# Gated cross-attention and expert block on eight cores: values weighed per head instead of keys, a new tail of the attention, and a new order

## The chip, the cores and the metric

One Trainium2 chip, all 8 of its cores. Each core computes 128 of the 1024 output tokens (half of one of the 4 batches) and nothing is exchanged. The metric is the device time in microseconds (us) of the slowest core; lower is better.

## The reference

```
x = x + tanh(g_xattn) * xattn(ctx, layernorm(x))
x = x + tanh(g_ffn)   * ffn(layernorm(x))

xattn: xn = LN(ctx), ln = LN(latents)            # 256 context and 256 latent tokens, 128 channels
       q = ln @ Wq / 8 ; k, v = [rope(xn @ Wk); ln @ Wk], [xn; ln] @ Wv     # 8 heads of 64
       out = softmax(q k^T) v ; return out @ Wo
ffn:   routed = top-2 of softmax(z @ Wr + br), renormalised
       sum over 8 experts e of routed[e] * (relu(z @ W1[e] + b1[e]) @ W2[e] + b2[e])   # 128 -> 512 -> 128
```

## The kernel before

All queues are written out by hand: each engine has one list of calls, and semaphores tie them together. There is no loop over tokens; a core's 128 own tokens are one tile, and the 512 key tokens (256 of context, 256 latents) are four.

1. Loads (`SP`), all on one queue in the order of use: tokens, small tables, keys' and queries' weights per pair of heads (`qk`), the rope table, `wvo_raw` (Wv transposed and Wo in one piece of 512 KB), eight experts (`w12`), `b2`.
2. TensorE runs dummy bf16 products (`keep_warm`), turns the normalised tokens (`ctx_tr`, `lat_tr`), projects keys and queries per pair, and turns the keys' tokens back into rows (`keys_to_tokens`).
3. Rope: VectorE multiplies the projected keys by the table (`rope_products`), GpSimd moves the rotated half over partitions in four copies and adds it (`turn_keys`), for pairs 1, 2, 3. Pair 0 needs none of this: its queries exist in a turned form too.
4. Scores (`scores`): two heads of a pair as two products of 64 rows of the array each, 512 columns. VectorE takes the maximum, ScalarE the exponential with its sum. TensorE turns the probabilities (`transpose_probs`).
5. In place of values the kernel weighs the normalised tokens themselves (`weigh_keys`), and multiplies by Wv Wo of the head (`w_vo`, made once by `value_output_products` and scaled with the gate). For the precision each operand is split in two float32r parts (`pt_hi`, `pt_lo`, `keys_hi`, `keys_lo`), and a product is three (`three`, lines 272 to 274). Softmax's 1/sum is applied per head when `add_head` adds the head's result (`project_out`) to one of two running sums; the token itself is in the even one.
6. The second normalisation: the two sums and minus the mean are turned and summed in PSUM (lines 462 to 466) and ScalarE copies the result (`centred_t`). VectorE meanwhile works out 1/std in a chain of small steps (`z_step`), which TensorE spreads over the partitions (line 473, below: the wide product). Experts 0 to 2 (`EARLY`) are projected from the tokens that are centred and not yet scaled, and scaled afterwards by VectorE (`scale_early`).
7. Experts: 4 products up and 4 down for each, ScalarE applies relu, VectorE sums with the routing weights. GpSimd sums `b2`.

A float32 product is two records on TensorE in the profile, a transposition or a bf16 or float32r product is one.

Of the kernel before, what the change touches and what calls it, by code (L numbers as in the profile page):

```python
# [11 lines left out]
P = 128  # L12
ALU = mybir.AluOpType
# [39 lines left out]
def flamingo_kernel(nc, dims, tokens_in, small_in, rope_in, qk_in, wvo_in, b2_in, w12_in, out):  # L53
# [10 lines left out]
    with ExitStack() as ctx:  # L64
# [21 lines left out]
        wvo_raw = sb("wvo_raw", [P, NP, 2, D])  # L86
# [11 lines left out]
        keys_hi = sb("keys_hi", [P, KT, D], F32R)  # L98
        keys_lo = sb("keys_lo", [P, KT, D], F32R)
# [3 lines left out]
        w_vo = sb("w_vo", [P, NH, D])  # L103
# [9 lines left out]
        pt_hi = sb("pt_hi", [P, NP, KT, 2, P], F32R)  # L113
        pt_lo = sb("pt_lo", [P, NP, KT, 2, P], F32R)
        u_t = sb("u_t", [P, NP, 2, P])

        acc_even = sb("acc_even", [P, D])
        acc_odd = sb("acc_odd", [P, D])
# [5 lines left out]
        z_sums = sb("z_sums", [P, 2])  # L124
        z_neg_mean = sb("z_neg_mean", [P, 1])
# [7 lines left out]
        EARLY = 3  # L133
# [17 lines left out]
        HIGH_ORDER = (0, 1, 3, 2, 4, 5, 7, 6)  # L151
        banks = [bank(f"bank{n}") for n in range(8)]

        ctx_turn_banks = [banks[7], banks[6]]
        lat_turn_banks = [banks[3], banks[2]]
        key_ctx_banks = [banks[6], banks[0], banks[2], banks[6]]
        key_lat_banks = [banks[3], banks[4], banks[5], banks[1]]
        query_banks = [banks[4], banks[1], banks[7], banks[0]]
        keys_bank = banks[5]
        vo_banks = [banks[1], banks[2]]  # L160
        score_banks = [banks[3], banks[4], banks[0], banks[7], banks[3], banks[7], banks[2], banks[1]]
        turn_banks = [banks[6], banks[4], banks[6], banks[5], banks[5], banks[7], banks[3], banks[5]]
        u_banks = [banks[4], banks[0], banks[7], banks[6]]
        y_banks = [banks[2], banks[3], banks[4], banks[1], banks[7], banks[3], banks[2], banks[4]]

        warm_bank, centred_bank, wide_bank, logit_bank = banks[6], banks[5], banks[7], banks[4]
        up_banks = [banks[6], banks[0], banks[1], banks[2]]
        down_banks = [banks[3], centred_bank, logit_bank]

        ld_ctx, ld_x, ld_small, ld_rope, ld_wvo, ld_b2 = (sem(f"ld_{n}") for n in ("ctx", "x", "small", "rope", "wvo", "b2"))  # L170
        ld_qk = [sem(f"ld_qk{p}") for p in range(NP)]
        ones_ok = sem("ones_ok")
        turned_ok = sem("turned_ok")
        shifted_ok = sem("shifted_ok")
        turn_added = sem("turn_added")
# [8 lines left out]
        keys_tok_tr = sem("keys_tok_tr")  # L184
        keys_hi_ok = sem("keys_hi_ok")
        keys_lo_ok = sem("keys_lo_ok")
# [12 lines left out]
        vo_mm = sem("vo_mm")  # L199
        vo_ok = [sem("vo_even_ok"), sem("vo_odd_ok")]  # L200
        sim_ok = [sem(f"sim_ok{n}") for n in range(NP)]
        max_ok = [sem(f"max_ok{n}") for n in range(NH)]
        exp_ok = [sem(f"exp_ok{n}") for n in range(NH)]
        sums_ok = sem("sums_ok")
        trp_ok = [sem(f"trp_ok{n}") for n in range(NH)]
        pt_hi_ok = sem("pt_hi_ok")
        pt_lo_ok = [sem(f"pt_lo_ok{n}") for n in range(NH)]
        u_mm = [sem(f"u_mm{n}") for n in range(NP)]
        u_ok = [sem(f"u_ok{n}") for n in range(NH)]
        y_mm = [sem(f"y_mm{n}") for n in range(NH)]  # L210
        even_added, odd_added = sem("even_added"), sem("odd_added")
        head_scale_ok = [sem(f"head_scale_ok{n}") for n in range(NP)]
# [20 lines left out]
        Z_STEPS = 6 + ROOT_STEPS - 1  # L233
# [14 lines left out]
        def _(sp):  # L248
# [8 lines left out]
            sp.dma_start(wvo_raw[:], wvo_in).then_inc(ld_wvo, 16)  # L257
# [9 lines left out]
        def _(pe):  # L267
            T = nc.tensor

            def three(dst, lhs, rhs, start, stop):  # L270

                T.matmul(dst, lhs[0], rhs[0], start=start, stop=False)  # L272
                T.matmul(dst, lhs[0], rhs[1], start=False, stop=False)  # L273
                return T.matmul(dst, lhs[1], rhs[0], start=False, stop=stop)  # L274
# [18 lines left out]
            def project_queries(p):  # L293
                pe.wait_ge(ld_qk[p], 16)
                pe.wait_ge(lat_t_ok, 1)
                if p == 0:
                    pe.wait_ge(turned_ok, 1)
# [4 lines left out]
            def keys_to_tokens(part):  # L302
                pe.wait_ge(lat_t_ok if part else ctx_t_ok, QT)
                for kt in range(part * QT, (part + 1) * QT):
                    last = T.transpose(keys_bank[:, tile(kt)], keys_t[:, tile(kt)], ident)
                last.then_inc(keys_tok_tr, 1)

            def scores(p):
# [3 lines left out]
                if p:  # L312
                    pe.wait_ge(turn_added, p)
# [11 lines left out]
            def value_output_products():  # L325
                pe.wait_ge(ld_wvo, 16)
                for p in range(NP):
                    for c in range(2):
# [9 lines left out]
            def weigh_keys(p):  # L338
                pe.wait_ge(keys_lo_ok, 1)
                for h in (2 * p, 2 * p + 1):  # L340
                    pe.wait_ge(pt_lo_ok[h], 1)
# [566 lines left out]
```

## Time and profile before

| | us |
|---|---|
| median of 3 runs | 50.83 (50.65 to 51.27) |
| the profiled execution's own time | 50.94 |
| its span on the slowest core (core 1) | 49.1 |
| spans of the eight cores | 47.8 to 49.1 |

The span goes from the first to the last instruction of a core; the time contains 1.84 us around it. All cores ran at the full granted TensorE clock. PE and PEld are TensorE's products and its weight loads, DVE is VectorE, ACT ScalarE, POOL GpSimd, SP the queue that issues the loads.

### The profile page before, as it was taken

The page shows a single profiled execution, that of the slowest core. Times are in us where ns is not written, and L with a number is a line of the kernel's source. Part 1 is how long each engine was busy: PE and PEld are TensorE (multiplying, and loading weights), DVE is VectorE, ACT ScalarE, POOL GpSimd, SP SyncE. Part 2 cuts the span into 40 slices and gives each one's busy share as a digit, 9 for nine tenths or more (in the row PEclk, how much of TensorE's full clock was granted, in tenths as well). Part 3 has the DMA queues.
Part 4 walks back from the last instruction along what each step waited for, and adds up shares of the span by engine and source line. Part 5 has one row for each costly group of instructions (what it writes and reads, how often), then busy time and mean ns, then how long its engine had stood idle before and what let it go on. Part 6 is the DMA issues. An engine that isn't in the chain of part 4 may idle for free.

```text
span 49.1 us, 1035 instructions; the slowest of 8 cores (47.8 to 49.1 us)
## 1 busy us (share of the span) xinstructions
PE 45.1 (92%) x343; PEld 39.0 (79%) x343; DVE 31.9 (65%) x101; ACT 27.3 (56%) x80; POOL 12.4 (25%) x27
## 2 busy tenths in 40 slices
PE   1999979999999989999999999999999999999900
PEld 1777859796778713999999988799999999999800
DVE  0049751399699899969779528865998862214520
ACT  3804099072059996699992330200699999548000
POOL 4200200048998870000000000000000089980000
PEclk9999999999999999999999999999999999999999
DMA  0388788989999979999820000000000000000001
GB/s 0 88 215 99 79 133 190 406 313 347 287 293 297 327 267 357 353 357 360 317 90 0 0 0 13 0 0 0 0 0 0 0 0 0 0 0 0 0 0 53
DMA packets 2740, 6.44 MB, mean 131 GB/s; under 512 B 432, under 2 KB 1328, under 8 KB 2736
## 3 DMA queue, kind: packets, MB, share of 16 engines
q1 hardware_dynamic: 2736, 6.39, 43.7%
q8 instruction: 2, 0.03, 0.3%
q14 instruction: 2, 0.02, 0.2%
HBM read 6.32 MB, written 0.07 MB: 130 GB/s over the span
## 4 chain that ended last, share of the span: by engine, by line
PE 58%; POOL 14%; DMA 13%; SPq 4%; issue 3%; DVE 2%; POOLq 0%; DVEq 0%
PE bank L370 15%; PE bank L384 15%; DMA rope<-in_rope 13%; POOL k_shifted L837 10%; PE bank L335 6%; POOL k_all L839 4%; PE bank L351 4%; PE bank L272 4%; PE bank L274 4%; PE bank L273 4%; PE bank L315 2%; DVE k_parts L596 1%; PE bank L356 1%; SPq L253 1%; SPq L252 1%
## 5 line engine op out<-in xcount | busy, mean ns | idle before, releaser
L384 PE MATMUL bank<-w,hidden 128*128 128x128 f32 x64 | 8.0, 275 | 0.0
L384 PEld LDWEIGHTS bank<-w,hidden 128*128 128x128 f32 x64 | 7.5, 192 | 0.0
L854 POOL TENSOR_TENSOR b_parts<-b,r_w 128x1024 f32<-128x1024 f32 x1 | 1.9, 1896 | 21.3 <-DVE r_w L805 21.3
L515 ACT ACTIVATE probs<-bank,neg_max 128x512 f32<-128x512 f32 x8 | 5.5, 687 | 3.2 <-DVE neg_max L600 3.2
L356 PE MATMUL bank<-warm 128*128 128x256 bf16 x30 | 6.1, 376 | 1.1 <-POOL warm L825 1.1
L534 ACT ACTIVATE hidden<-bank,small 128x128 f32<-128x128 f32 x20 | 5.5, 364 | 1.3 <-PE bank L384 1.3
L837 POOL COPY k_shifted<-k_parts 32x256 f32<-32x256 f32 x12 | 4.7, 393 | 5.2 <-DVE k_parts L596 4.5
L611 DVE TENSOR_TENSOR pt_lo<-bank,pt_hi 128x512 fp32r<-128x512 f32 x8 | 5.4, 685 | 0.7 <-ACT pt_hi L520 0.6
L356 PEld LDWEIGHTS bank<-warm 128*128 128x128 bf16 x30 | 3.9, 134 | 2.3 <-POOL warm L825 1.1
L600 DVE TENSOR_REDUCE neg_max<-bank 128x1 f32<-128x512 f32 x8 | 5.2, 682 | 0.5 <-PE bank L323 0.4
L534 ACT ACTIVATE hidden<-up_scaled,small 128x128 f32<-128x128 f32 x12 | 3.7, 388 | 3.2 <-DVE up_scaled L742 3.2
L814 DVE SCALAR_TENSOR_TENSOR y_acc<-bank,r_w,y_acc 128x128 f32<-128x128 f32 x7 | 2.5, 351 | 4.4 <-PE bank L384 4.2
L370 PE MATMUL bank<-z_t,w 128*128 128x128 f32 x40 | 5.3, 275 | 0.0
L520 ACT ACTIVATE pt_hi<-bank 128x512 fp32r<-128x512 f32 x8 | 4.8, 605 | 0.4 <-PE bank L335 0.4
L370 PEld LDWEIGHTS bank<-z_t,w 128*128 128x128 f32 x40 | 4.9, 192 | 0.0
L272 PE MATMUL bank<-pt_hi,keys_hi 128*128 128x256 f32 x16 | 4.8, 303 | 0.0
L274 PE MATMUL bank<-pt_hi,keys_lo 128*128 128x256 f32 x16 | 4.5, 282 | 0.0
L273 PE MATMUL bank<-pt_lo,keys_hi 128*128 128x256 f32 x16 | 4.5, 281 | 0.0
L335 PEld LDWEIGHTS bank<-ident,probs 128*128 128x128 f32 x32 | 3.6, 141 | 0.9 <-issue 0.8
L335 PE MATMUL bank<-ident,probs 128*128 128x128 f32 x32 | 4.2, 274 | 0.0
L315 PE MATMUL bank<-k_all,queries 64*128 64x512 f32 x12 | 3.4, 631 | 0.2 <-POOL k_all L839 0.2
L524 ACT ACTIVATE u_t<-bank 128x128 f32<-128x128 f32 x8 | 1.9, 280 | 2.4 <-PE bank L274 2.3
(113 smaller groups left out, 81.1 us busy)
## 6 DMA issues: line engine op xcount, KB each, us to landing
w<-in_w SPq DMA_DIRECT2D x8, 512.0 KB, 12.0
qk<-in_qk SPq DMA_DIRECT2D x4, 128.0 KB, 5.7
wvo_raw<-in_wvo SPq DMA_DIRECT2D x1, 512.0 KB, 6.9
b<-in_b SPq DMA_DIRECT2D x1, 512.0 KB, 15.6
tokens<-in_tokens SPq DMA_DIRECT2D x2, 128.0 KB, 2.2
rope<-in_rope SPq DMA_DIRECT2D x1, 256.0 KB, 6.4
out_x<-y_acc SPq DMA_DIRECT2D x1, 64.0 KB, 1.6
small<-in_small SPq DMA_DIRECT2D x1, 31.0 KB, 3.4
```

The lines of the kernel that those rows point to most:

```text
L272: T.matmul(dst, lhs[0], rhs[0], start=start, stop=False)
L273: T.matmul(dst, lhs[0], rhs[1], start=False, stop=False)
L274: return T.matmul(dst, lhs[1], rhs[0], start=False, stop=stop)
L335: last = T.transpose(turn_banks[h][:, tile(kt)], probs[:, h, tile(kt)], ident)
L356: T.matmul(dst[:, tile(0, 2)].rearrange("p (t q) -> p t q", q=P), warm[:], warm[:].rearrange("p (t q) -> p t q", t=1).broadcast_to([P, 2, ...
L370: last = T.matmul(up_banks[e % len(up_banks)][:, tile(t)], w12[:, e, tile(t)], (centred_t if e < EARLY else z_t)[:], start=True, stop=True)
L384: last = T.matmul(down_banks[e % len(down_banks)][:, 0:D], hidden[:, e % HIDDEN, t, :], w12[:, e, H + t * D:H + (t + 1) * D], start=t == 0 ...
L515: A.activation(probs[:, h, :], score_banks[h][:], ACT.Exp, bias=neg_max[:, h:h + 1], accum_out=sums[:, h:h + 1]).then_inc(exp_ok[h], 1)
L534: A.activation(hidden[:, e % HIDDEN, t, :], up_scaled[:, e, t, :] if e < EARLY else up_banks[e % len(up_banks)][:, tile(t)], ACT.Relu, bia ...
L600: V.tensor_reduce(neg_max[:, h:h + 1], score_banks[h][:], AX.X, ALU.max, negate=True).then_inc(max_ok[h], 1)
L611: V.tensor_tensor(pt_lo[:, h // 2, :, h % 2, :], turn_banks[h][:].rearrange("p (k q) -> p k q", k=KT), pt_hi[:, h // 2, :, h % 2, :], ALU. ...
L837: G.tensor_copy(k_shifted[own, p, :], k_parts[other, p, 1, :]).then_inc(shifted_ok, 1)
```

## The change

- Values are projected after all: four products of 128x512 (`project_values`), copied out by `head_values`. `keys_to_tokens`, the float32r splits and `value_output_products` go.
- `scaled_probs` multiplies the probabilities by 1/sum before they are turned (on POOL for heads 1, 2, 3, 7, on ACT for 0, 4, on DVE for 5, 6), and 1/sum is worked out per head.
- `weigh_values` multiplies turned probabilities by values in float32: 4 token tiles by 2 heads, each product 64 columns of the array wide, the even head into partitions 0 to 63 of a bank, the odd one into 64 to 127.
- Wo is applied once per pair, with the sum over pairs in PSUM, and twice: `project_tokens` gives the tokens' rows, `project_centred` gives them turned and centred, with Wo less its row means (`wo_sums`, `centre_wo`) and the token less its mean (`centre_own`, `turn_own`). `add_head` and the three turning products go.
- GpSimd's additions for pairs 1 and 3 go to VectorE (`add_shifted`).
- `wvo_raw` comes as two loads of 256 KB, `wv` and `wo`. Four experts are projected early instead of three.
- Bank assignments and the order on every engine are new.

```diff
-        EARLY = 3
+        EARLY = 4
...
-            sp.dma_start(wvo_raw[:], wvo_in).then_inc(ld_wvo, 16)
+            sp.dma_start(wv[:], wv_in).then_inc(ld_wv, 16)
+            sp.dma_start(wo[:], wo_in).then_inc(ld_wo, 16)
...
-            def value_output_products():
...
+            def project_values(kt):
+                pe.wait_ge(ld_wv, 16)
+                if kt < QT:
+                    pe.wait_ge(ctx_t_ok, kt + 1)
+                else:
+                    pe.wait_ge(lat_t_ok, kt - QT + 1)
...
-                pe.wait_ge(exp_ok[h], 1)
+                pe.wait_ge(probs_ok[h], 1)
...
+            def weigh_values(p):
+                pair = (2 * p, 2 * p + 1)
                 for kt in range(KT):
+                    pe.wait_ge(v_ok[kt], 1)
+                for h in pair:
+                    pe.wait_ge(turned_ok[h], 1)
+                for kt in range(KT):
+                    for h in pair:
+                        last = T.matmul(out_banks[p][rows(h), 0:P], values[:, kt, HEAD_DIM * h:HEAD_DIM * (h + 1)], turned[:, h, kt, :],
+                                        start=kt == 0, stop=kt == KT - 1)
+                last.then_inc(o_mm[p], 1)
+            def turn_own():
+                pe.wait_ge(own_centred_ok, 1)
+                T.matmul(centred_bank[:, 0:P], own_centred[:], ident, start=True, stop=False)
+            def project_centred(p):
+                pe.wait_ge(wo_centred_ok, 1)
+                pe.wait_ge(o_ok[p], 1)
+                done = T.matmul(centred_bank[:, 0:P], wo_centred[:, p, :], o_t[:, p, :], start=False, stop=p == NP - 1)
+                if p == NP - 1:
+                    done.then_inc(centred_tr, 1)
+            def project_tokens(p):
+                pe.wait_ge(ld_wo, 16)
+                pe.wait_ge(o_ok[p], 1)
+                done = T.matmul(token_bank[:, 0:D], o_t[:, p, :], wo[:, p, :], start=p == 0, stop=p == NP - 1)
+                if p == NP - 1:
+                    done.then_inc(tokens_mm, 1)
...
-            keys_to_tokens(0)
             project_context(0)
             project_queries(0)
+            pe.wait_ge(lat_t_ok, 2)
...
+            project_centred(1)
+            transpose_probs(6)
...
+            weigh_values(2)
+            weigh_values(3)
+            project_tokens(0)
+            project_centred(2)
+            project_tokens(1)
+            project_centred(3)
+            project_tokens(2)
+            project_tokens(3)
...
-                if e + 3 < E:
-                    expert_up(e + 3)
+                if e + EARLY < E:
+                    expert_up(e + EARLY)
...
+            def head_values(kt):
+                act.wait_ge(v_mm[kt], 1)
+                A.activation(values[:, kt, :], value_banks[kt][:], ACT.Copy).then_inc(v_ok[kt], 1)
...
+            def scaled_probs(h):
+                act.wait_ge(exp_ok[h], 1)
+                act.wait_ge(head_scale_ok, SCALE_ORDER.index(h) + 1)
+                A.activation(probs[:, h, :], probs[:, h, :], ACT.Copy, scale=head_scale[:, h:h + 1]).then_inc(probs_ok[h], 1)
...
+            def head_outputs(p):
+                act.wait_ge(gates_ok, 1)
+                act.wait_ge(o_mm[p], 1)
+                A.activation(o_t[:, p, :], out_banks[p][:, 0:P], ACT.Copy, scale=tanh_gates[:, 0:1]).then_inc(o_ok[p], 1)
...
+            def wo_sums():
+                dve.wait_ge(ld_wo, 16)
+                V.tensor_reduce(wo_sum[:], wo[:], AX.X, ALU.add).then_inc(wo_sum_ok, 1)
...
-            dve.wait_ge(even_added, NP)
-            dve.wait_ge(odd_added, NP)
-            step(V.tensor_scalar(z_neg_mean[:], z_sums[:, 0:1], z_sums[:, 1:2], -1.0 / D, ALU.add, ALU.mult))
-            step(V.tensor_tensor(x_acc[:], acc_even[:], acc_odd[:], ALU.add))
+            dve.wait_ge(tokens_mm, 1)
+            step(V.tensor_tensor(x_acc[:], token_bank[:, 0:D], tokens[:, OWN, :], ALU.add))
...
-            scale_early(2)
+            for e in range(2, EARLY):
+                scale_early(e)
...
+            def add_shifted(p):
+                pool.wait_ge(shifted_ok[p], 4)
+                G.tensor_tensor(k_all[:, p, CONTEXT], k_parts[:, p, 0, :], k_shifted[:, p, :], ALU.add).then_inc(turn_added[p], 1)
+            def centre_wo():
+                pool.wait_ge(wo_sum_ok, 1)
+                G.tensor_scalar(wo_mean[:], wo_sum[:], 1.0 / D, None, ALU.mult).then_inc(wo_mean_ok, 1)
+                pool.wait_ge(wo_mean_ok, 1)
+                G.tensor_tensor(wo_centred[:], wo[:], wo_mean[:].rearrange("p (n o) -> p n o", o=1).broadcast_to([P, NP, D]), ALU.subtract).then_inc(wo_centred_ok, 1)
+            def centre_own():
+                pool.wait_ge(moments_ok[1], QT)
+            turn_query()
+            pool.wait_ge(q_turned_ok, 1)
+            shift_keys(1)
+            pool.wait_ge(shifted_ok[1], 4)
+            shift_keys(2)
+            add_shifted(2)
+            pool.wait_ge(turn_added[2], 1)
+            shift_keys(3)
+            pool.wait_ge(shifted_ok[3], 4)
+            scaled_probs(1)
+            scaled_probs(2)
+            scaled_probs(3)
+            centre_own()
+            centre_wo()
+            scaled_probs(7)
```

TensorE's queue from the first scores on, before (L315 is `scores`, L329 the product of Wv and Wo, L291 `project_latents`, L335 `transpose_probs`, L272 to L274 `weigh_keys`):

```order
L323 MATMUL bank<-k_parts,queries 128x256 x2
L315 MATMUL bank<-k_all,queries 128x512 x2
L329 MATMUL bank<-wvo_raw 128x128 x8
L291 MATMUL bank<-keys_t,qk 128x256
L335 MATMUL bank<-ident,probs 128x128 x8
L291 MATMUL bank<-keys_t,qk 128x256
L315 MATMUL bank<-k_all,queries 128x512 x4
L335 MATMUL bank<-ident,probs 128x128 x8
L272 MATMUL bank<-pt_hi,keys_hi 128x256
```

and now (L299 `scores`, L315 `project_values`, L320 `transpose_probs`, L281 `project_latents`, L331 `weigh_values`, L337 `turn_own`):

```order
L307 MATMUL bank<-k_parts,queries 128x256 x2
L299 MATMUL bank<-k_all,queries 128x512 x4
L315 MATMUL bank<-wv,keys_t 128x512 x3
L320 MATMUL bank<-ident,probs 128x128 x4
L281 MATMUL bank<-keys_t,qk 128x256
L320 MATMUL bank<-ident,probs 128x128 x12
L299 MATMUL bank<-k_all,queries 128x512 x2
L331 MATMUL bank<-turned,values 64x128 x16
L337 MATMUL bank<-ident,own_centred 128x128
```

The scores of pair 3 stand behind three value products and four heads' transpositions; those of pair 2 directly follow pair 1's.

TensorE's queue at the end of the attention, before (L351 `project_out`, L462 to L466 the three turning products, L370 `expert_up`, L473 the wide product):

```order
L274 MATMUL bank<-pt_hi,keys_lo 128x256
L351 MATMUL bank<-w_vo,u_t 128x128 x4
L356 MATMUL bank<-warm 128x256 x3
L462 MATMUL bank<-ident,acc_even 128x128
L464 MATMUL bank<-ident,acc_odd 128x128
L466 MATMUL bank<-ident,z_neg_mean 128x128
L356 MATMUL bank<-warm 128x256 x3
L370 MATMUL bank<-centred_t,w 128x128 x6
L473 MATMUL bank<-ident,z_rstd 128x128
```

and now (L349 `project_tokens`, L342 `project_centred`, L465 the wide product):

```order
L331 MATMUL bank<-turned,values 64x128 x16
L349 MATMUL bank<-wo,o_t 128x128
L342 MATMUL bank<-o_t,wo_centred 128x128
L349 MATMUL bank<-wo,o_t 128x128
L342 MATMUL bank<-o_t,wo_centred 128x128
L349 MATMUL bank<-wo,o_t 128x128 x2
L356 MATMUL bank<-warm 128x256 x3
L370 MATMUL bank<-centred_t,w 128x128 x6
L465 MATMUL bank<-ident,z_rstd 128x128
```

The turned sum is now complete two products ahead of the tokens' rows, from which the chain of 1/std starts.

## Rows read from the trace of the kernel before

**Rows 1.** Spans and granted TensorE clock of the cores.
```profile
core 1: 49.1 us, clock 1.000
...
core 7: 47.8 us, clock 1.000
```
**Rows 2.** The page's first part: busy time of each engine and its share.
```profile
PE 45.1 (92%) x343; PEld 39.0 (79%) x343; DVE 31.9 (65%) x101; ACT 27.3 (56%) x80; POOL 12.4 (25%) x27
```
**Rows 3.** Chain of waits in order of time: start, length, what.
```profile
3.11 6.36 DMA rope<-in_rope
...
9.56 0.70 DVE k_parts L596
...
18.32 1.13 PE bank L315 x4
...
20.47 0.12 PE bank L272
...
21.90 0.87 PE bank L335 x8
...
28.89 0.44 PE bank L351 x4
...
31.33 0.33 PE bank L356 x3
...
35.98 0.89 PE bank L384 x8
```
**Rows 4.** Timeline of PE: start, length, engine, line, count, idle before.
```profile
8.37 0.60 PE L284 MATMUL bank<-keys_t,qk 128*128 128x256 f32 x2
8.80 0.27 PE L277 MATMUL bank<-warm 128*128 128x256 bf16 x1
...
10.11 0.27 PE L277 MATMUL bank<-warm 128*128 128x256 bf16 x1
...
14.03 1.09 PE L329 MATMUL bank<-wvo_raw 64*128 64x128 f32 x16
15.04 0.70 PE L291 MATMUL bank<-keys_t,qk 128*128 128x256 f32 x2
...
18.32 1.13 PE L315 MATMUL bank<-k_all,queries 64*128 64x512 f32 x4 [0.21 <-POOL k_all L839]
19.38 1.09 PE L335 MATMUL bank<-ident,probs 128*128 128x128 f32 x8
...
33.14 0.39 PE L473 MATMUL bank<-ident,z_rstd 128*128 128x128 f32 x2
```
**Rows 5.** Issues of `qk` 2 and 3 and of `wvo_raw`; DMA to landing of `qk`, of `wvo_raw`.
```profile
3.58 0.90 SPq L256 DMA_DIRECT2D qk<-in_qk  x2
...
4.52 0.44 SPq L257 DMA_DIRECT2D wvo_raw<-in_wvo  x1
...
DMA to landing us min/median/max: 3.4/5.7/6.4
...
DMA to landing us min/median/max: 6.9/6.9/6.9
```
**Rows 6.** Timeline of DVE at the second normalisation.
```profile
30.71 0.28 DVE L750 TENSOR_TENSOR x_acc<-acc_even,acc_odd 128x128 f32<-128x128 f32 x1
...
32.52 0.35 DVE L657 SCALAR_TENSOR_TENSOR z_rstd<-z_q,z_rstd 128x1 f32<-128x1 f32 x2
```
**Rows 7.** Groups by form on POOL.
```profile
L837 POOL COPY k_shifted<-k_parts 32x256 f32<-32x256 f32 x12 | 4.7, 393 | 5.2 <-DVE k_parts L596 4.5
...
L858 POOL TENSOR_TENSOR b_parts<-b_parts 128x512 f32<-128x512 f32 x1 | 1.3, 1264 | 0.1
```
**Rows 8.** Groups by line: the softmax stage on ACT and DVE.
```profile
L515 ACT ACTIVATE probs<-bank,neg_max 128x512 f32<-128x512 f32 x8 | 5.5, 687 | 3.2 <-DVE neg_max L600 3.2
...
L600 DVE TENSOR_REDUCE neg_max<-bank 128x1 f32<-128x512 f32 x8 | 5.2, 682 | 0.5 <-PE bank L323 0.4
...
L520 ACT ACTIVATE pt_hi<-bank 128x512 fp32r<-128x512 f32 x8 | 4.8, 605 | 0.4 <-PE bank L335 0.4
```

More of the change, by code:

```diff
@@ L85, in flamingo_kernel @@
         qk = [qk_tile[:, p] for p in range(NP)]
-        wvo_raw = sb("wvo_raw", [P, NP, 2, D])
+        wv = sb("wv", [P, INNER])
+        wo = sb("wo", [P, NP, D])
         b2 = sb("b2", [P, E, D])
@@ L112, in flamingo_kernel @@
         tanh_gates = sb("tanh_gates", [P, 2])
[L113 to L118, printed above, removed]
+        turned = sb("turned", [P, NH, KT, P])
+        o_t = sb("o_t", [P, NP, P])
         x_acc = sb("x_acc", [P, D])
@@ L168, in flamingo_kernel @@
-        down_banks = [banks[3], centred_bank, logit_bank]
-        ld_ctx, ld_x, ld_small, ld_rope, ld_wvo, ld_b2 = (sem(f"ld_{n}") for n in ("ctx", "x", "small", "rope", "wvo", "b2"))
+        MAX_ORDER = (1, 0, 2, 3, 4, 5, 7, 6)
+        SCALE_ORDER = (1, 2, 0, 3, 4, 5, 7, 6)
+        ctx_turn_banks = [banks[0], banks[6]]
+        lat_turn_banks = [banks[7], banks[1]]
+        key_ctx_banks = [banks[5], banks[6], banks[6], banks[5]]
+        key_lat_banks = [banks[3], banks[0], banks[1], banks[0]]
@@ L171, in flamingo_kernel @@
+        up_banks = [banks[2], banks[3], banks[4], banks[5]]
+        down_banks = [banks[6], centred_bank, logit_bank]
+        ld_ctx, ld_x, ld_small, ld_rope, ld_wv, ld_wo, ld_b2 = (sem(f"ld_{n}") for n in ("ctx", "x", "small", "rope", "wv", "wo", "b2"))
         ld_qk = [sem(f"ld_qk{p}") for p in range(NP)]
         ones_ok = sem("ones_ok")
-        turned_ok = sem("turned_ok")
-        shifted_ok = sem("shifted_ok")
-        turn_added = sem("turn_added")
+        q_turned_ok = sem("q_turned_ok")
@@ L176, in flamingo_kernel @@
+        shifted_ok = {n: sem(f"shifted_ok{n}") for n in range(1, NP)}
+        turn_added = {n: sem(f"turn_added{n}") for n in range(1, NP)}
         ident_ok = sem("ident_ok")
@@ L323, in scores @@
                     T.matmul(sims[:, CONTEXT], queries[rows(c), 0, :], k_parts[rows(c), p, 1, :], start=False, stop=True).then_inc(sim_ok[p], 1)
-            def value_output_products():
-                pe.wait_ge(ld_wvo, 16)
-                for p in range(NP):
-                    for c in range(2):
-                        last = T.matmul(vo_banks[c][:, tile(p)], wvo_raw[rows(c), p, 0, :], wvo_raw[rows(c), p, 1, :], start=True, stop=True)
-                last.then_inc(vo_mm, 1)
+            def project_values(kt):
[4 more added lines that the diff above has]
+                    pe.wait_ge(lat_t_ok, kt - QT + 1)
+                T.matmul(value_banks[kt][:], keys_t[:, tile(kt)], wv[:], start=True, stop=True).then_inc(v_mm[kt], 1)
             def transpose_probs(h):
-                pe.wait_ge(exp_ok[h], 1)
+                pe.wait_ge(probs_ok[h], 1)
                 for kt in range(KT):
@@ L465, in _ @@
-            pe.wait_ge(z_step, 1)
-            T.matmul(centred_bank[:, 0:P], z_neg_mean[:].broadcast_to([P, P]), ident, start=False, stop=True).then_inc(centred_tr, 1)
+            scores(2)
+            pe.wait_ge(rope_ok[3], 1)
+            project_values(3)
+            pe.wait_ge(exp_ok[1], 1)
+            project_values(1)
+            pe.wait_ge(exp_ok[2], 1)
+            project_values(0)
+            transpose_probs(1)
+            pe.wait_ge(exp_ok[3], 1)
+            project_latents(3)
@@ new lines, in _ @@
+            pe.wait_ge(exp_ok[0], 1)
+            transpose_probs(2)
+            pe.wait_ge(v_ok[1], 1)
+            transpose_probs(3)
+            pe.wait_ge(exp_ok[4], 1)
+            transpose_probs(0)
+            pe.wait_ge(exp_ok[5], 1)
+            pe.wait_ge(turned_ok[2], 1)
+            scores(3)
+            weigh_values(1)
+            weigh_values(0)
+            turn_own()
+            transpose_probs(4)
+            project_centred(0)
+            pe.wait_ge(o_ok[1], 1)
+            transpose_probs(5)
```

330 lines of the change are left out of this document (116 added, 214 removed).

## The prediction

> **What bounds the kernel now.** I read the cores first: all run at the full clock, and their spans lie between 47.8 and 49.1 us, so the slowest one is 1.3 us behind the fastest [rows 1]. The page's busy shares come next: TensorE is busy for 92% of the span, VectorE for 65%, ScalarE for 56% [rows 2]. That alone does not say that TensorE ends the kernel, so the third view is the chain of waits. Up to 18.3 us it runs through the rope table's load, VectorE's product with it and GpSimd's shifts; from 18.32 us to the end it is TensorE alone [rows 3]. Before 18.3 TensorE has work too and waits for the chain for only 0.21 us when the scores of pair 3 come up [rows 4]. So the kernel is bound by TensorE's queue from about 10 us on, and a change to the attention is worth what it takes from or adds to that queue between there and the wide product at 33.14 us. Behind the wide product stand the same 58 products in both versions (ups and downs of the experts, those of 1 begun before it), so the rest of the span keeps its length unless something there comes late.
>
> **Prices on TensorE.** Four 128x128 float32 products take 0.89 us [rows 3], 0.22 each. One of 256 columns takes 0.43 (8.37 to 8.80), so one of 512 takes 0.86. A transposition is one record and takes 0.11. A float32r triple of `weigh_keys` takes 12 records in 1.43 us per pair (20.47 to 21.90) [rows 3]. Products that use half of the array's rows go two at a time: eight of them, 16 records, take 1.01 us from start to the next product, and eight full ones would take 1.78 [rows 4]. The 0.12 us over half of 1.78 is the change back to the full array; between the scores of pair 3 and the transpositions it is 1.06 less 0.90, so 0.16. I take 0.14 per change.
>
> **What goes from that stretch.** The Wv Wo products 1.01 us; `weigh_keys` 4 x 1.43 = 5.72; four of the eight `project_out` 4 x 0.22 = 0.88; the other four, with the waits between them, three dummy products and the three turning products, the whole of 28.89 to 31.33, 2.44 [rows 3]; the wait for GpSimd 0.21. Together 10.26 us.
>
> **What comes.**
> - Four value products of 512 columns: 4 x 0.86 = 3.44.
> - `weigh_values`: 32 products that use half of the array's columns. No row of before shows such a product. From below it is bounded by the half-row products, two at a time: 8 in 0.89, so 3.56 us for the four pairs. From above by full products one after the other: 32 x 0.2225 = 7.12. I take the lower end, since the two heads of each step lie in different halves and alternate in the queue just as the half-row ones do, which is the nearest row [rows 4]; 7.12 stays as a rival.
> - Nine full products (the token, four of `project_centred`, four of `project_tokens`): 9 x 0.2225 = 2.00.
> - Changes between the full and a divided array: 4 before, 7 after (in and out for the scores of pairs 0 to 2, in for pair 3, over to columns, out, in, out), 3 x 0.14 = 0.42. Between nothing and 0.2 each they are worth 0 to 0.6.
> - A wait ahead of the wide product. The last `project_tokens` starts the chain of 1/std. Its result is visible 0.44 us after its start, then VectorE needs from the start of `x_acc` to the end of `z_rstd` 32.87 less 30.71 = 2.16 us [rows 6], and 0.05 for the semaphore: 2.65. TensorE meanwhile has that product 0.22, three dummies 0.33 and six expert products 1.34: 1.89. It waits 0.76 us. In before the wait was for `centred_t`, inside the stretch that I removed or kept alike; here `centred_t` comes in time, as it is complete two products earlier.
>
> The sum is 10.18 us.
>
> **The start.** Before, this stretch begins with the projection of pair 2 at 10.11 [rows 4], behind two transpositions. After it begins with pair 2's queries, when `qk` of pair 2 has landed, 3.58 + 6.4 = 9.98 us [rows 5]: 0.1 us earlier. Rope's first product ends at 10.26 and is wanted at 9.98 + 0.22 + 0.43 + 0.22 = 10.85, so the rope load has 0.6 us of slack, and GpSimd has more: pair 3's shifted keys are wanted only behind the values.
>
> Net: 10.18 - 10.26 - 0.1 = -0.18 us. The wide product starts at 32.96 instead of 33.14.
>
> **What lies beside it.**
> - ScalarE: eight exponentials as before, and ten copies or scalings of 512 columns (three values, five turned, two scaled) in place of nine such copies and eight small ones. One takes 0.6 us [rows 8], so this is 0.6 us more, less the eight small ones; no step of TensorE stands directly behind them except at pair 0, with about 0.6 us in hand. The table load of tanh moves to a place where ScalarE waits for the first maximum.
> - VectorE loses eight subtractions of 512 columns and the eight additions of `add_head`, and gets four copies and two scalings of 512: it is freer than before. `wo_sums` waits for the second half of what was `wvo_raw`, landed at 4.52 + 6.9 = 11.4 [rows 5], wanted at about 12.9.
> - The values need `wv` at 9.98 + 0.22 + 0.43 + 0.22 + 0.11 + 0.43 = 11.4 us. It is the first half of a load that landed at 11.4, so on this core it costs nothing; on a core where that load is later it can cost 0.3.
> - GpSimd scales four heads. No row shows this form. From below, a copy of 256 columns takes 0.39 and one of 512 at most twice that, 0.8; from above an addition of 512 takes 1.26 [rows 7]. The first three are wanted between 19 and 20.5 us and start at about 17.2: 3 x 0.8 ends at 19.6, in time, 3 x 1.26 ends at 21.0 and would hold TensorE for some 0.5 us. It is one input and one output as the copy is, so I take the lower end and keep +0.5.
> - Around the last pair, from the scores of pair 3 to `turned` of head 7, the path is 1.13 (scores) [rows 3], 0.68 (first maximum), 1.37 (two exponentials) [rows 8], an estimated 0.8 for reading the sum, 1/sum and the semaphores between, 0.3 to 0.7 for the scaling, 1.1 for two heads turned and 0.7 for the copy: 6.1 to 6.5 us. TensorE's own work between is 0.9 + 0.14 (scores), 1.78 + 0.28 (two pairs weighed), 0.67 (three full products), 1.8 (four heads turned), 0.14 + 0.89 (pair 2 weighed), 6.6 in all. It hides, just; with GpSimd's upper price it costs 0.3.
> - A fourth early expert adds one VectorE step of 512 columns, some 0.7 us, ahead of the routing weights. The first weighted sum has to be there before the fourth down stage, which starts 24 products (5.3 us) behind the first one at 35.98 [rows 3], at 41.3; I keep 0.2 for that.
>
> The profiled execution took 50.94 us, so the sum gives 50.76. The median of the runs shown is 50.83, 0.1 lower than that execution. With the small risks above (all of one sign) I forecast 50.8 us: no change that can be told, as about 2% (1.0 us) is what a measurement of this kernel can tell.
>
> **A rule of the skill at the largest term.** The half-row products of before run at twice the rate of full ones [rows 4]. For column halves the Trainium skill (TensorE: Matmul & The Clock Gate, "Why this matters for your kernels") states 2.38 times for three tiles, that is 0.79 of the ideal. As an estimate from that page, a pair would take 1.12 us instead of 0.89, the sum would be 0.9 us longer, and the time 51.7. No row of before decides between the two.
>
> **Rivals.**
> - *Column halves do not run together.* Against it: half-rows do. For it: the two heads of a step read the same 128 rows of SBUF with different moving data, which no product of before does. Every pair costs 1.78 instead of 0.89, +3.56, 54.3 us. It decides from 1.15 us per pair on; below that the time stays within 2%. This is the side of slower. Chance 0.12.
> - *Weight loads are not hidden.* Weight loads of full products go beside products now; if those of column halves did not, 64 loads of half width, 0.055 each (half of a record's 0.11), would be added: +3.5, 54.3 us. Chance 0.05. The same page of the Trainium skill ("Part 3: Packing small matmuls — row/col tiling") says that a load overlaps a running product only where the row group differs, which column halves do not; in before, full-array loads overlap all the same.
> - *A rate between.* About 1.1 us per pair: +0.9, 51.7 us. Chance 0.07.
> - *Lateness is absorbed.* The slowest core is 1.3 us behind the fastest, and its chain runs through the rope load. With 0.6 us of slack for rope, and if the queries' loads land early, its start gains 0.6; if the changes of the array cost nothing, 0.4 more: 50.76 - 1.0 = 49.7 us. Against it: on this core `qk` of pair 2 landed at 9.98, no earlier. Chance 0.12.
>
> **How the numbers follow.** The forecast has 0.64: 0.56 within 2%, 0.04 either side. The absorbed lateness adds 0.12 to faster; serial columns and bare loads 0.17 to slower; the rate between 0.04 to same and 0.03 to slower. Faster 0.16, same 0.60, slower 0.24. The range goes from 49.5 (the absorbed case and a little) to 52.4 (the rate between with GpSimd's 0.5 and the small risks); what is left out is chiefly the two cases at 54.3.
>
> **What would show it.** Right: 16 records of `weigh_values` take about 0.9 us; four value products 3.4 us; an idle time of about 0.8 us on TensorE ahead of the wide product, ended by VectorE's `z_rstd`, and hardly any other from 11 us on; the wide product near 33.0. Wrong: pairs of 1.8 us, TensorE waiting for `probs_ok` of a GpSimd head or for a copy of ScalarE, values waiting for `wv`, or a down stage that waits for the routing.

## The result, and the profile after

The changed kernel took 53.2 us (median of 5 runs, 53.0 to 53.31), the kernel before 50.76 beside it (median of 5). The ratio is 1.046, with a 95% interval of 1.040 to 1.052: slower by about 2.4 us, outside the predicted range of 49.5 to 52.4. Here and below, medians and ranges cover the executions in which no die ran at a lower clock; the ratios also leave out those more than 1.5% above the fastest of their kernel.

The page's first part, and of its fifth part the costliest groups that are new. TensorE's busy time is the same 45.1 us as before, but its share of the span is 89% where it was 92% [rows 2]: nothing was added to its work, it waits more. GpSimd went from 12.4 to 19.3 us.

```profile
PE 45.1 (89%) x340; PEld 35.7 (70%) x340; DVE 28.7 (56%) x94; ACT 27.5 (54%) x76; POOL 19.3 (38%) x32
...
L812 POOL TENSOR_SCALAR probs<-probs,head_scale 128x512 f32<-128x512 f32 x4 | 6.5, 1633 | 3.1 <-DVE head_scale L604 3.0
...
L331 PEld LDWEIGHTS bank<-turned,values 128*64 128x64 f32 x64 | 3.5, 137 | 1.0 <-issue 0.9
L331 PE MATMUL bank<-turned,values 128*64 128x128 f32 x64 | 4.0, 277 | 0.0
```

What TensorE waits for on the slowest core (core 6): in all, times, longest. The two lines left out are a wait for `warm` at the very start, which every version has, and 0.2 us for `normed`, also ahead of the attention.

```profile
PE bank L320 <- POOL probs L812: 1.6, 3, 0.9
...
PE bank L465 <- DVE z_rstd L639: 0.6, 1, 0.6
```

TensorE's timeline on that core, which answers to [rows 4]. L320 is `transpose_probs`, L315 `project_values`, L331 `weigh_values` of two pairs, L465 the wide product.

```profile
16.33 2.84 PE L315 MATMUL bank<-wv,keys_t 128*128 128x512 f32 x6
19.01 0.60 PE L320 MATMUL bank<-ident,probs 128*128 128x128 f32 x4
19.45 0.60 PE L281 MATMUL bank<-keys_t,qk 128*128 128x256 f32 x2
20.29 0.63 PE L320 MATMUL bank<-ident,probs 128*128 128x128 f32 x4 [0.24 <-POOL probs L812]
21.83 1.06 PE L320 MATMUL bank<-ident,probs 128*128 128x128 f32 x8 [0.91 <-POOL probs L812]
...
23.89 1.97 PE L331 MATMUL bank<-turned,values 128*64 128x128 f32 x32
25.78 0.49 PE L337 MATMUL bank<-ident,own_centred 128*128 128x128 f32 x2
...
27.43 0.60 PE L320 MATMUL bank<-ident,probs 128*128 128x128 f32 x4
28.46 0.66 PE L320 MATMUL bank<-ident,probs 128*128 128x128 f32 x4 [0.43 <-POOL probs L812]
29.04 2.04 PE L331 MATMUL bank<-turned,values 128*64 128x128 f32 x32
31.01 0.49 PE L349 MATMUL bank<-wo,o_t 128*128 128x128 f32 x2
...
32.78 1.50 PE L370 MATMUL bank<-centred_t,w 128*128 128x128 f32 x12
34.89 0.49 PE L465 MATMUL bank<-ident,z_rstd 128*128 128x128 f32 x2 [0.60 <-DVE z_rstd L639]
```

GpSimd's timeline beside it: three scalings in 4.65 us, 1.55 each, and the one of head 7 in 1.84.

```profile
17.04 4.65 POOL L812 TENSOR_SCALAR probs<-probs,head_scale 128x512 f32<-128x512 f32 x3
...
22.55 1.04 POOL L832 TENSOR_TENSOR wo_centred<-wo,wo_mean 128x512 f32<-128x512 f32 x1
26.57 1.84 POOL L812 TENSOR_SCALAR probs<-probs,head_scale 128x512 f32<-128x512 f32 x1 [2.98 <-DVE head_scale L604]
```

The chain of waits, which answers to [rows 3]. From 18.3 us on it was TensorE alone; now it runs twice over GpSimd.

```profile
18.58 3.11 POOL probs L812 x2
21.83 1.06 PE bank L320 x8
...
26.57 1.85 POOL probs L812
28.46 0.66 PE bank L320 x4
29.11 1.97 PE bank L331 x32
```

Three readings follow. The wide product starts at 34.89 us; it was forecast at 32.96 and stood at 33.14 before. From it to the start of the last VectorE step (`y_acc`) it is 13.7 us, and was 13.6 before, so the loss within the span lies ahead of it. And the three waits for GpSimd sum to 1.6 us.

That sum is too small, and the timeline says by how much. An idle time counts only from the modelled end of the last product, while in an unbroken row the next product starts before that end. So compare starts. The row 19.45 to 20.29 (0.84 us) holds two records of a projection, 0.43 in an unbroken row; 20.29 to 21.83 (1.54) holds four transpositions, 0.48 in an unbroken row; 27.43 to 28.46 (1.03) four more, the last ones ahead of head 7. The unbroken ones are in the profile of `e12_spread_again` below: 19.40 to 19.83, a third of 19.83 to 21.27, half of 26.00 to 26.97. The waits cost 0.41 + 1.06 + 0.55 = 2.0 us.

### The profile page after: what moved, and what is told of

It reads as the page before. It is cut to its first block, busy times and chain, and to the rows that moved or that the text cites. A ratio compares the mean times of both kernels' runs of the same rounds, so it can differ in the third digit from the quotient of the medians.

```text
span 50.9 us, 1029 instructions; the slowest of 8 cores (50.2 to 50.9 us)
## 1 busy us (share of the span) xinstructions
PE 45.1 (89%) x340; PEld 35.7 (70%) x340; DVE 28.7 (56%) x94; ACT 27.5 (54%) x76; POOL 19.3 (38%) x32
## 4 chain that ended last, share of the span: by engine, by line
PE 60%; DVE 15%; POOL 10%; DMA 7%; issue 2%; SPq 1%; DVEq 0%; POOLq 0%
PE bank L384 14%; PE bank L370 12%; POOL probs L812 10%; PE bank L331 8%; DMA tokens<-in_tokens 7%; DVE neg_max L600 6%; PE bank L274 4%; PE bank L320 3%; PE bank L281 3%; PE bank L289 2%; PE bank L349 2%; PE bank L299 2%; PE bank L315 2%; PE bank L303 1%; PE bank L267 1%
## 5 line engine op out<-in xcount | busy, mean ns | idle before, releaser
L812 POOL TENSOR_SCALAR probs<-probs,head_scale 128x512 f32<-128x512 f32 x4 | 6.5, 1633 | 3.1 <-DVE head_scale L604 3.0
L526 ACT ACTIVATE hidden<-up_scaled,small 128x128 f32<-128x128 f32 x16 | 4.9, 387 | 4.3 <-DVE up_scaled L719 4.3
L858 POOL TENSOR_TENSOR b_parts<-b,r_w 128x1024 f32<-128x1024 f32 x1 | 1.9, 1899 | 13.6 <-DVE r_w L781 13.6
L320 PE MATMUL bank<-ident,probs 128*128 128x128 f32 x32 | 4.7, 276 | 1.6 <-POOL probs L812 1.6
L320 PEld LDWEIGHTS bank<-ident,probs 128*128 128x128 f32 x32 | 3.6, 141 | 2.9 <-issue 1.9
L526 ACT ACTIVATE hidden<-bank,small 128x128 f32<-128x128 f32 x16 | 4.4, 372 | 1.3 <-PE bank L384 1.3
L613 DVE COPY turned<-bank 128x512 f32<-128x512 f32 x3 | 2.1, 691 | 3.8 <-PE bank L320 3.8
L370 PE MATMUL bank<-z_t,w 128*128 128x128 f32 x32 | 4.2, 275 | 0.0
L331 PEld LDWEIGHTS bank<-turned,values 128*64 128x64 f32 x64 | 3.5, 137 | 1.0 <-issue 0.9
L331 PE MATMUL bank<-turned,values 128*64 128x128 f32 x64 | 4.0, 277 | 0.0
L511 ACT ACTIVATE turned<-bank 128x512 f32<-128x512 f32 x5 | 3.0, 595 | 1.9 <-PE bank L320 1.7
L370 PE MATMUL bank<-centred_t,w 128*128 128x128 f32 x32 | 4.0, 278 | 0.0
L370 PEld LDWEIGHTS bank<-z_t,w 128*128 128x128 f32 x32 | 3.9, 192 | 0.0
L315 PE MATMUL bank<-wv,keys_t 128*128 128x512 f32 x8 | 3.9, 605 | 0.0
```

The source lines that it names most:

```text
L315: T.matmul(value_banks[kt][:], keys_t[:, tile(kt)], wv[:], start=True, stop=True).then_inc(v_mm[kt], 1)
L320: last = T.transpose(turn_banks[h][:, tile(kt)], probs[:, h, tile(kt)], ident)
L331: last = T.matmul(out_banks[p][rows(h), 0:P], values[:, kt, HEAD_DIM * h:HEAD_DIM * (h + 1)], turned[:, h, kt, :], start=kt == 0, stop=kt ...
L370: last = T.matmul(up_banks[e % len(up_banks)][:, tile(t)], w12[:, e, tile(t)], (centred_t if e < EARLY else z_t)[:], start=True, stop=True)
L511: A.activation(turned[:, h], turn_banks[h][:].rearrange("p (k q) -> p k q", k=KT), ACT.Copy).then_inc(turned_ok[h], 1)
L526: A.activation(hidden[:, e % HIDDEN, t, :], up_scaled[:, e, t, :] if e < EARLY else up_banks[e % len(up_banks)][:, tile(t)], ACT.Relu, bia ...
```

## The experiments

Theory A: GpSimd's scaling costs 1.55 to 1.84 us per head in place of the 0.8 to 1.26 of the prediction, and TensorE's transpositions wait for it. Rivals: the column halves, the load of `wv`, or the new tail of the attention hold the time. All kernels are the changed one with the edit shown; each but `e9_pool_forms` was timed beside the kernel before on the same chip.

**e1_pool_tt: the same scalings in another form.**

```diff
-                G.tensor_scalar(probs[:, h, :], probs[:, h, :], head_scale[:, h:h + 1], None, ALU.mult)...
+                G.tensor_tensor(probs[:, h, :], probs[:, h, :], head_scale[:, h:h + 1].broadcast_to([P, KT * P]), ALU.mult)...
```

> The changed kernel, with GpSimd's four scalings written as a multiplication of two tensors, the second 1/sum repeated over the columns. Theory A (the price of GpSimd's scaling, 1.55 us each, is the loss): the form of centre_wo took 1.04 us, so the first three end near 20.2 instead of 21.7 us, the waits of 0.24 + 0.91 + 0.43 us ahead of the transpositions shrink to 0.2 or less, and the time falls by about 1.4 us, to 51.8. Theory B (the waits only stand in for the next one, such as a copy of ScalarE or the softmax of pair 3, and the loss comes from the value products, the changes of the array and the loads): less than 0.5 us is gained, 52.7 or more.

Measured 51.94 us (51.8 to 52.14, 4 runs), ratio 1.018 (1.008 to 1.027). The group of GpSimd and TensorE's waits on the slowest core:

```profile
L812 POOL TENSOR_TENSOR probs<-probs,head_scale 128x512 f32<-128x512 f32 x4 | 4.3, 1082 | 3.0 <-DVE head_scale L604 2.9
```
```profile
PE bank L465 <- DVE z_rstd L639: 0.6, 1, 0.6
...
PE bank L320 <- DVE probs L609: 0.3, 1, 0.3
```

One form of one instruction, with the same data and order, takes away the waits for GpSimd and over half of the loss (1.8% is left of 4.6%).

**e2_spread and e12_spread_again: GpSimd scales two heads, ScalarE three, VectorE three.**

```diff
 ScalarE:  -scaled_probs(0)  +scaled_probs(2)  +scaled_probs(3)
 VectorE:  +scaled_probs(7)
 GpSimd:   scaled_probs(1)  -scaled_probs(2)  -scaled_probs(3)  +scaled_probs(0)  ...  -scaled_probs(7)
```

> The changed kernel, with the scalings handed out anew: GpSimd only heads 1 and 0, ScalarE 2, 3 and 4, VectorE 5, 6 and 7. Theory A: GpSimd's two end at 18.6 and 20.1 us, both ahead of their transpositions; ScalarE and VectorE take 0.6 and 0.48 us for one. The waits of 1.6 us fall to about 0.4, the time to 52.0 or below. Theory B: 52.7 or more, as ScalarE's queue is now late by as much as GpSimd's was.

Measured 51.33 us (51.03 to 51.84, 10 runs), ratio 1.004 (1.000 to 1.009), at the edge of what can be told from the kernel before. It was run again on another chip:

> The kernel of e2_spread once more (GpSimd scales two heads, ScalarE three, VectorE three, all else as the changed kernel): 51.3 us. The prediction without its step on GpSimd stands if this lies within 0.5 us of the kernel before; if it lies 1 us over it, another step of the prediction was off too.

51.38 us (51.03 to 51.9, 12 runs), ratio 1.007 (1.003 to 1.011): some 0.35 us slower than before, small but clear of nothing. Its TensorE on the slowest core (core 2) has no wait for scaled probabilities; the 12 transpositions are one row:

```profile
19.40 0.60 PE L281 MATMUL bank<-keys_t,qk 128*128 128x256 f32 x2
19.83 1.47 PE L320 MATMUL bank<-ident,probs 128*128 128x128 f32 x12
21.27 1.13 PE L299 MATMUL bank<-k_all,queries 64*128 64x512 f32 x4
...
26.00 1.04 PE L320 MATMUL bank<-ident,probs 128*128 128x128 f32 x8
26.97 2.04 PE L331 MATMUL bank<-turned,values 128*64 128x128 f32 x32
...
32.81 0.49 PE L465 MATMUL bank<-ident,z_rstd 128*128 128x128 f32 x2 [0.60 <-DVE z_rstd L640]
```

Scaling by the other two engines, 512 columns each, same kernel:

```profile
L507 ACT ACTIVATE probs<-probs,head_scale 128x512 f32<-128x512 f32 x3 | 2.2, 745 | 0.0
```
```profile
L610 DVE TENSOR_SCALAR probs<-probs,head_scale 128x512 f32<-128x512 f32 x3 | 1.4, 481 | 0.1
```

The wide product stands at 32.81 us, 2.08 earlier than in the changed kernel, of which 0.05 was there before the first scaling was wanted (19.40 against 19.45); the rest is the 2.0 worked out from the starts. So who scales which head accounts for about 2.0 of the 2.4 us between forecast and result.

**e3_left_out: no scaling by GpSimd at all.**

```diff
-            scaled_probs(1)
-            scaled_probs(2)
-            scaled_probs(3)
...
-            scaled_probs(7)
```

> The changed kernel without GpSimd's four scalings (heads 1, 2, 3 and 7 go into the weighing with unscaled probabilities; the other four are scaled as before). It is the floor of what these four can cost. Theory A: 1.6 us less, 51.6. Theory B: 52.7 or more.

The transpositions of these four heads wait for the exponentials instead. Measured 51.73 us (51.09 to 52.33, 9 runs), ratio 1.008 (1.002 to 1.015). Leaving the work out gains no more than placing it well (e2): the two agree within their intervals.

**e9_pool_forms: what the form costs.** Head 1 multiplied by the constant 1.0, head 2 only copied, head 3 as a product of two tensors, head 7 as in the changed kernel; heads 1 and 2 are thus not scaled.

> A measurement of GpSimd's prices at 512 columns, inside the changed kernel: head 1 is multiplied by the constant 1 instead of 1/sum, head 2 is only copied into another tile, head 3 is multiplied by 1/sum repeated over the columns, head 7 stays as it was. What is left out: the scaling of heads 1 and 2. Theory A (the form with a scalar from memory is what is slow): constant and copy take 0.8 us or less, head 7 1.55 to 1.85. Theory B (any GpSimd step of 512 columns costs over 1.2 us): all of them 1.2 to 1.85.

One run, 52.23 us. GpSimd's timeline, all at 512 columns:

```profile
17.58 1.49 POOL L813 TENSOR_SCALAR probs<-probs 128x512 f32<-128x512 f32 x1
19.02 0.61 POOL L815 COPY turned<-probs 128x512 f32<-128x512 f32 x1
19.60 1.04 POOL L817 TENSOR_TENSOR probs<-probs,head_scale 128x512 f32<-128x512 f32 x1
...
25.60 1.84 POOL L819 TENSOR_SCALAR probs<-probs,head_scale 128x512 f32<-128x512 f32 x1 [3.06 <-DVE head_scale L604]
```

The operation with a scalar takes 1.49 us even where the scalar is a constant, 2.4 times the copy and 1.4 times the product of two tensors. Fetching a scalar per partition is not what makes it slow. So neither expectation held whole: the copy is cheap as theory A had it, the constant is not. Why the operation with a scalar is the dearest no run shows.

**e4_half_in_a_row: do the column halves need to alternate?** Four products of one half, then four of the other.

```diff
-                for kt in range(KT):
-                    for h in pair:
+                for h in pair:
+                    for kt in range(KT):
```

> The changed kernel, with the eight products of a pair in another order: four of the even head, then four of the odd one, so that neighbours in the queue use the same half of the columns. It tests why a pair took 0.95 us. Theory A (two products run together only if they stand side by side): 1.8 us per pair, about 3.4 us more in all, 56.5. Theory B (a product of half the columns is cheap by itself, whatever stands beside it): no change, 53.2.

Measured 54.05 us (54.04 to 54.65, 4 runs), ratio 1.061 (1.051 to 1.072). Two pairs:

```profile
24.19 2.57 PE L331 MATMUL bank<-turned,values 128*64 128x128 f32 x32
26.69 0.49 PE L337 MATMUL bank<-ident,own_centred 128*128 128x128 f32 x2
```

They take 2.50 us where alternating ones take 1.89 (23.89 to 25.78), 1.25 per pair in place of 0.95. Neither expectation held: a half kept in a row is slower, but far from one product at a time (1.78 per pair). The price over four pairs, 1.2 us, is in the span of the slowest core as 1.4 (52.3 against 50.9) and in the time as about 0.8. Why it is 1.25 stays open.

**e5_rows_first: the tail.** The last `project_tokens`, from which the chain of 1/std starts, ahead of the last `project_centred`.

```diff
             project_tokens(0)
-            project_centred(2)
             project_tokens(1)
-            project_centred(3)
             project_tokens(2)
+            project_centred(2)
             project_tokens(3)
+            project_centred(3)
```

> The changed kernel, with the six products at the end of the attention in another order: the last project_tokens stands ahead of the last project_centred. The chain of 1/std starts 0.2 us earlier, centred_t is ready 0.45 us later. Theory A (the wait of 0.6 us ahead of the wide product is real time on TensorE's queue): 0.2 us less, 53.0. Theory B (centred_t then ends a wait of the same size): 53.2.

Measured 53.64 us (53.26 to 54.43, 4 runs), ratio 1.052 (1.043 to 1.061), which overlaps that of the changed kernel. TensorE's wait for `z_rstd` is gone on all cores, and the stretch is shorter as theory A had it: on core 0, from the first `project_tokens` to the wide product, 3.65 us (30.75 to 34.40) against 3.88 (30.34 to 34.22) in the changed kernel. A gain of 0.2 us does not show in the time. The profiled execution is the slowest of the four (54.43), and its slowest core (core 7) waited for `wv`:

```profile
PE bank L315 <- DMA wv<-in_wv: 2.0, 1, 2.0
PE bank L320 <- POOL probs L812: 1.4, 2, 0.9
```

**e7_spread_rows_first (e2 and e5 together) and e8_stats_from_psum** (e7, and the token added in PSUM by a product with the identity, so that VectorE takes its statistics from PSUM and copies `x_acc` later).

> The scalings handed out anew as in e2_spread, with the products' order of e5_rows_first. Theory A: 0.2 to 0.3 us less than e2_spread's 51.3, 51.1, level with the kernel before. Theory B: 51.3.

> As e7_spread_rows_first, and the core's own tokens enter the sum in PSUM by a product with the identity (0.22 us on TensorE), so that the statistics are taken straight from PSUM; the sum is copied out beside the wide product. The chain of 1/std loses a step of 0.33 us, the queue gains 0.22. Theory A: the wait ahead of the wide product goes from 0.6 in e2_spread to about 0, the time 0.1 to 0.2 below e7_spread_rows_first, 51.0 or just below the kernel before. Theory B: nothing over e7_spread_rows_first.

52.06 us (51.91 to 52.1, 6 runs), ratio 1.023 (1.017 to 1.029), and 51.75 (51.33 to 52.89, 6 runs), ratio 1.016 (1.008 to 1.024). Neither gained what the shorter chain promised, though the stretch from the first `project_tokens` to the wide product is again 3.65 us in e7 (core 2, 28.59 to 32.24) against 3.87 in e12 (core 4, 28.43 to 32.30). What ends the slowest cores lies elsewhere. e7's cores span 48.2 to 50.4 us. Its slowest one (core 6) waited 1.7 us for `wv`. The next two (cores 0 and 1, 50.0 and 50.2 us) had the wide product as early as the quick cores, at 32.37 and 32.54; they ended late because the store of the output took 3.2 us from issue to landing, against 1.5 or 1.6 on the other six. In e8's profile it is three cores (2.7 to 3.1 us), the slowest one among them. In the profiles of before, of the changed kernel, and of e1, e2, e3, e4, e5, e9 and e12 the store takes 1.5 to 1.7 us on every core.

**e10_values_later, beside e8 again (e11_stats_again): is the load of `wv` the leftover?** The first value product goes behind the scores of pairs 0 to 2, and its copy behind three exponentials.

```diff
-            project_values(2)
             pe.wait_ge(rope_ok[0], 1)
             project_context(3)
...
             scores(2)
+            project_values(2)
```

> The kernel of e8_stats_from_psum with the first value product (tokens 256 to 383) moved behind the scores of pairs 0 to 2, into another bank, and its copy behind three exponentials on ScalarE. wv is then wanted at about 15.5 us instead of 11.4. Theory late loads (some core gets wv late in most executions, and TensorE then waits for it): the undisturbed cores lose about 0.3 us, as the scores of pair 2 now wait for GpSimd's addition, but the slowest core is no longer over 1 us behind the median core; no core's trace shows a wait of the value products for wv, and the time is 0.3 to 0.8 us under the repeated e8, about 51.1. Rival (the spread of the cores comes from earlier loads, tokens and qk, that both versions want at the same time): no gain, 51.7 to 52.0.

> The kernel of e8_stats_from_psum once more, to stand on one chip beside e10 and e12: 51.7 us as there if its time is the kernel's own; if the execution order of the chip's loads decides, 51.2 to 52.2.

51.63 us (51.07 to 52.24, 12 runs), ratio 1.011 (1.007 to 1.015), and 51.57 (51.04 to 52.04, 12 runs), ratio 1.006 (1.002 to 1.010). No wait for `wv` is in e10's profile, its cores lie within 48.5 to 49.2 us, but the median does not fall. All of its cores wait elsewhere instead:

```profile
PE bank L300 <- POOL k_all L831: 0.4, 1, 0.4
PE bank L304 <- DVE k_parts L588: 0.2, 1, 0.2
```

This decides less than was meant. On this chip e11's profile has no wait for `wv` on any core either, so in the profiled executions there was nothing to take away. Its slowest cores (0 and 5, 49.6 us) are late by the store of the output once more, 2.9 and 3.0 us; in e10 it lands in 1.5 to 1.6 on every core. The slowest core of e11, and that of e10 (issue, KB, us to landing):

```profile
out_x<-y_acc SPq DMA_DIRECT2D x1, 64.0 KB, 3.0
```
```profile
out_x<-y_acc SPq DMA_DIRECT2D x1, 64.0 KB, 1.6
```

What the twelve executions of each show is that moving the first value product does not bring the slowest core in: it spans 49.2 to 50.3 us in e10 and 49.0 to 50.3 in e11. A wait of 1.7 or 2.0 us for `wv` is real in the two executions that show it; how often it comes, whether the slow store is of these kernels or of chance, and what causes it, stays open. No version beat the kernel before.

## Why the prediction was wrong

- **The step that failed** is the one on GpSimd: "It is one input and one output as the copy is, so I take the lower end and keep +0.5". The number of inputs does not set the price. The copy alone was as predicted (0.61 us, bound 0.8), the scaling took 1.55 to 1.84, above even the upper bound of 1.26, since an addition of two tensors is not the dearest form. The Trainium skill (GPSIMD Engine Reference, "4.1 Engine selection") calls operations with one input roughly line-rate on GpSimd; for the copy the nearest rows agree (0.61 us against 0.68 for VectorE's copy of 512 columns, which reads PSUM), for the operation with a scalar they do not (1.55 against VectorE's 0.48 for the same scaling in `e12_spread_again`).
- **Its consequence was seen in kind and missed in size.** "TensorE waiting for `probs_ok` of a GpSimd head" stood among the signs of a wrong prediction. 3 x 1.55 from 17.04 ends at 21.7, where the text had 21.0 for the upper bound. And head 7, put at 0.3 to 0.7 us on a path of 6.1 to 6.5 against 6.6, took 1.84 and held TensorE for 0.55 us. That 0.3 to 0.7 came from no row and lay below the prediction's own lower bound of 0.8 for GpSimd.
- **What bounds the kernel**: right for before. For after it is no longer TensorE's queue alone; the chain passes over GpSimd.
- **Column halves**: right. Alternating pairs take 0.95 to 0.98 us each with the changes of the array; the prediction had 0.89 and 0.14 per change, 1.92 for two pairs, against 1.89 (23.89 to 25.78) and 1.97 (29.04 to 31.01). The rivals "do not run together" and "a rate between" fall. The estimate from the Trainium skill (TensorE: Matmul & The Clock Gate, "Why this matters for your kernels") was 1.12 per pair, 2.38 with a change for two; the trace doesn't agree here.
- **Weight loads**: hidden, as the prediction took them. 64 loads are busy for 3.5 us and the row of products has no idle time beside them. The same page's rule of the Trainium skill ("Part 3: Packing small matmuls — row/col tiling"), that a load overlaps only where the row group differs, is not borne out for alternating halves. Whether loads make the 0.3 us more per pair in e4 no run shows.
- **Values**: three of them 2.68 us with the way into the transpositions (16.33 to 19.01), predicted 2.58. Right.
- **The wait ahead of the wide product**: predicted 0.76. The profile's idle time says 0.60; start to start it is 34.89 less 32.78, 2.11 us, for six products worth 1.34: 0.77. Right. In e5 and e7 another order of the products took the profile's idle time away and shortened the stretch by 0.2 us; the medians don't show it.
- **The expert part**: "the rest of the span keeps its length" is right, 13.7 us and 13.6.
- **`wv`**: "on this core it costs nothing" holds for the slowest core of the changed kernel, which has no wait for it. "On a core where that load is later it can cost 0.3" was right for single cores of e1, e2, e3, e5 and e12, which waited 0.3 to 0.5, and too small for one core each of e5 and e7, which waited 2.0 and 1.7.
- **The sum without GpSimd's step.** With the scalings placed well (e12) the wide product of the slowest core is at 32.81, forecast 32.96. The cores reach the attention at different times, so the price of the change is better read on one core at a time, from a product that both versions have: the second `project_latents` near 9 us, which stands just ahead of the stretch that the sum counts. Before on core 7, e12 on core 0 and the changed kernel on core 6, from that product to the wide one:

```profile
8.70 0.60 PE L291 MATMUL bank<-keys_t,qk 128*128 128x256 f32 x2
31.84 0.39 PE L473 MATMUL bank<-ident,z_rstd 128*128 128x128 f32 x2
```
```profile
9.14 0.60 PE L281 MATMUL bank<-keys_t,qk 128*128 128x256 f32 x2
32.38 0.49 PE L465 MATMUL bank<-ident,z_rstd 128*128 128x128 f32 x2 [0.61 <-DVE z_rstd L640]
```
```profile
9.63 0.60 PE L281 MATMUL bank<-keys_t,qk 128*128 128x256 f32 x2
```

  That is 23.14, 23.24 and 25.26 us (9.63 to 34.89), and each is the shortest of its eight cores, or within 0.01 us of it. So placed well the change lengthens an undisturbed queue by 0.1 us, and as it was handed out by 2.1. The prediction's own terms, without a wait for GpSimd before, give 10.18 less 10.05 less 0.1, that is 0.03: right within 0.1 us.
- **A wait that was priced too low.** The base of the sum, 33.14, is of the slowest core, whose stretch was 23.69 us (9.45 to 33.14). It had waited for `k_all` ahead of the scores of pair 3, and the sum took the profile's 0.21 us for that. From start to start it was 0.47: the scores of pairs 2 and 3 take 2.40 us on it (16.98 to 19.38), and 1.93 on core 0, which did not wait (17.34 to 19.27).

```profile
16.98 1.13 PE L315 MATMUL bank<-k_all,queries 64*128 64x512 f32 x4
```
```profile
17.34 2.01 PE L315 MATMUL bank<-k_all,queries 64*128 64x512 f32 x8
19.27 1.09 PE L335 MATMUL bank<-ident,probs 128*128 128x128 f32 x8
```

  The slowest core of e12 begins at 9.45 too and has no such wait, and so its wide product comes 0.33 us earlier than before's. That is luck of the core compared more than the rival "lateness is absorbed": in the profile of e2, the same kernel, the slowest core has the wide product at 33.52, and the cores' spans lie no closer together than before.
- **What stays over.** By the ratios the well-placed version is 0.2 to 0.35 us slower than before, where -0.18 was forecast. 0.1 of it is the queue; the next point may hold another 0.1; the rest was not told apart.
- **The forecast's own base**: it held the time around the span at 1.84 us. It was 2.35 in the changed kernel's first execution (53.25 less 50.9) and 2.13 in e12's (51.03 less 48.9). Over several executions the difference is smaller: a median of 2.0 in the changed kernel's five and in e12's twelve, against 1.87 in the 29 of before beside e12. What it is made of no run shows, so some 0.1 us of a median and up to 0.5 of a single execution's time stays unexplained.

## What to carry to other kernels

Price an operation by its own form (operation, operand kinds, size), not by the number of its inputs: where the trace has no row of it on that engine, the range has to reach past the nearest rows, above all for several such steps in a row that feed the bounding engine. When several engines can do a small step, compare its price on each: here 1.55 us on GpSimd, 0.75 on ScalarE, 0.48 on VectorE for the same 512 columns, and spreading it took the 2 us back. Measure a wait from start to start against an unbroken row; the idle time in the profile was 1.6 us where the delay was 2.0, and 0.21 where it was 0.47. And before a slow core is put down to the stage under study, look at where each core loses its time: in the profiles of e8 and e11 the slowest ones had only a slow last store.

## What the runs showed of the hardware that was not expected

- GpSimd, float32, 128 partitions x 512 columns, both sides in SBUF: a copy 0.61 us, a product of two tensors (one broadcast along the columns) 1.04 to 1.08, an operation with a constant 1.49, with a scalar per partition 1.55 in a row and 1.84 after an idle time of 3 us. The order is not that of the number of inputs.
- Float32 products of half the array's columns: two halves alternating 0.95 us per eight products, the same half four times in a row 1.25.
- A wait of TensorE costs 0.12 to 0.26 us more than the idle time that the profile shows for it (0.41 against 0.24, 1.06 against 0.91, 0.55 against 0.43, 0.77 against 0.60, and 0.47 against 0.21 ahead of products of 512 columns).
- The store of 64 KB at the end lands 1.5 to 1.7 us after its issue on most cores, and after 2.7 to 3.2 us on two or three cores in the profiles of e7, e8 and e11.
